# Four graph layers over eight graphs: layer 0 of the next graph between the two attention steps, its picks in the attention loop, its counts in the second step

## The chip, the cores and the metric

One core of a Trainium2 chip runs the whole program. The metric is the device time of one execution in microseconds (us); the median of several runs is compared.

## What is computed

For each of 8 graphs of 1024 nodes with 128 channels (`x`, 8x1024x128) and a 0/1 adjacency matrix (`adj`, 8x1024x1024, about one entry in 64 set), four layers follow each other, each added to its input and layer-normed:

```python
# layer 0: maximum over the first 25 neighbours, then a linear layer
scores = where(adj != 0, -arange(N), -inf); vals, idx = top_k(scores, 25)
agg = where(vals > -inf, x[idx], -inf).max(axis=2)
agg = where(degree <= 25, maximum(agg, 0), agg)
L0 = relu(concat([x, agg]) @ W + b)
# layers 1 and 2: z = x W (+ b); e = leaky_relu(s1[:, None] + s2[None, :], 0.2)
L12 = elu(softmax(where(adj > 0, e, -9e15)) @ z)
# layer 3: att = softmax((x Wq) x^T / sqrt(128) + (adj == 1 ? 0 : -1000))
for W, b in ((W0, b0), (W1, b1)): x = tanh(att @ (x W + b))
# each: x = layernorm(x + L(x))
```

## The kernel before

The nodes of a graph lie in T = 8 tiles of 128 rows. Five engines run programs of their own, written out by hand, each with a `graph(b)` for graph b in a loop of three passes over two graphs (0 to 5), then graphs 6 and 7; semaphores (`signal`) join them. An engine executes its program in order, so an instruction that waits holds all behind it. Work on graph b is interleaved with the preparation of graph b+1 and b+2.

Preparation of a graph's layer 0 has these parts. **Feed** (`feed`, `turn_adj`, `pack`): ScalarE converts a tile of `adj` to bf16 (`convert`, L438), TensorE transposes it into the PSUM bank `spare` (L625), ScalarE copies it to `adj_t` (`take_turned`, L453), and TensorE packs it for the lists (L635); a feed does a pair of tiles. **Lists**, on VectorE: `find_keys` and `find_members` turn a packed pair into the row numbers of each node's first 20 neighbours. **Gathers** (`gather`, L422), on GpSimd: 20 indirect DMAs for each tile into a ring of three buffers; tile t waits for the pooling of tile t-3. **Pooling** (`pool_tile`, L1010 and L1012), on VectorE: the maximum over a tile's 20 gathered rows. **Counts** (`count`, `take_count`): TensorE sums `adj_t` into running neighbour numbers in `spare` (L656, L658), ScalarE copies each to `running` (L460), eight of them for each half of the nodes. **Picks** (`make_hot`, `pick`, `max_pick`): for each of neighbours 21 to 25 and each half, ten in all, VectorE marks the entries of `running` equal to a number (`hot`, L1039, two halves), TensorE multiplies them with x (L670, into `spare`), and VectorE takes the maximum into `best_t` (L1050). The picks of a graph are numbered 0 to 9; a pick needs the maximum of the one before, since both use `spare`.

Graph b runs: layer 0 (transposes of x at L706 and of `isolated` at L784, projection L695, the pooled rows L795 and L799, norm), `gat` 1 and `gat` 2 (transposes L706; scores L716 to L723, reduced on VectorE from L1097; `row_gain` L503; `probs_t` L1114; heads L752 and L757; ELU; norm), and attention: transposes L706, queries L811, then a loop over eight tiles with logits (L834, L837), the row maximum (L1160), the exponential (L553), the reciprocal's diagonal (L1167), transposing matmuls (L850) and their copy (L560); the first step's product (L824), its tanh (L563) and projection (L695); the second step's product (L873), its tanh (L571), the addition (L1182) and the norm (`layer_norm`, L1079 last; `norm_half` on ScalarE, L486, norms tiles 4 to 7).

`SIDE` says at which place of VectorE's `graph(b)` which lists and poolings of a later graph stand, as (work, graphs ahead, pair or tile). `ATTENTION_PICKS` maps a tile of the attention loop to the pick that follows it. `FEED` maps a layer to (graphs ahead, pair) that is fed in it. Picks 0 and 1 of graph b+1 are in `gat` 1 of graph b, 2 and 3 in `gat` 2, 4 to 6 in the attention loop, 7 after the first step, 8 ahead of the second, 9 behind it, and then the eight counts of b+2, one by one between TensorE and ScalarE. The transposes of x for layer 0 of b+1 come after these. Graph 0 is prepared in a start-up ahead of the loop, with 24 picks and no other graph to run beside it.

## Time and profile before

| what | value |
|---|---|
| median of 3 runs | 2252.52 us (2237.07 to 2255.79) |
| profiled execution | 2239.21 us, its span 2237.4 us |
| TensorE matmul busy | 1708.1 us, 76% of the span |
| VectorE busy | 1498.5 us, 67% |
| GpSimd (indirect DMA) | 1265.2 us, 57% |
| ScalarE busy | 683.2 us, 31% |
| mean granted TensorE clock | 0.865 |

The span is from the first to the last instruction. Start-up, six graphs in the loop and two behind it share it; the windows view gives the engines' busy time between any two moments, the timeline gives single instructions in order with the idle time ahead of them and what ended it.

### The profile page before, as it was taken

The numbers are of one execution on the slowest core, as the hardware profiler recorded it, in microseconds if no ns is written. First come the engines' busy times: TensorE is split into PE (matmuls) and PEld (weight loads), VectorE is DVE, ScalarE is ACT, GpSimd is POOL, SyncE is SP. The second block draws the span as 40 slices with busy tenths as digits, with TensorE's granted clock in tenths as the row PEclk, the third lists the DMA queues.
The fourth block names the chain that finished last, engine by engine and source line by source line (L and its number), as shares of the span: only waits on it lengthen the run. The fifth ranks groups of instructions, "written<-read, shape, count | busy, mean of one in ns | idle before, by whom it ended". The sixth has DMA issues, their size and how long they took to land.

```text
span 2237.4 us, 28990 instructions
## 1 busy us (share of the span) xinstructions
PE 1708.1 (76%) x9486; PEld 1286.6 (58%) x9486; DVE 1498.5 (67%) x3602; ACT 683.2 (31%) x1372; POOL 1265.2 (57%) x1245
## 2 busy tenths in 40 slices
PE   4666687887679777797778786797878876795777
PEld 2444466565556556564655565565665655565655
DVE  6456686578866687677865788576865788655531
ACT  4100223423243222423334222433234232431242
POOL 5553576467744776547754776647764677544000
PEclk9987887997789888897889987898879987897889
DMA  4111122323222322313222322323223231212010
GB/s 142 48 32 47 56 69 62 102 61 107 68 70 67 101 75 59 104 58 89 69 74 81 88 89 60 87 75 88 69 62 102 60 106 50 74 47 62 1 57 10
DMA packets 76094, 158.15 MB, mean 71 GB/s; under 512 B 22685, under 2 KB 39978, under 8 KB 75946
## 3 DMA queue, kind: packets, MB, share of 16 engines
q0 software_dynamic: 39168, 80.29, 13.3%
q1 hardware_dynamic: 36778, 75.98, 10.4%
q8 instruction: 81, 1.33, 0.2%
q14 instruction: 67, 0.55, 0.1%
HBM read 151.99 MB, written 4.19 MB: 70 GB/s over the span
## 4 chain that ended last, share of the span: by engine, by line
PE 42%; DVE 28%; DVEq 10%; ACT 9%; issue 6%; POOL 3%; DMA 0%; POOLq 0%; ACTq 0%
PE spare L670 13%; DVEq L65 7%; PE big L757 6%; DVE probs_t L1114 5%; PE big L873 4%; PE side L850 4%; DVE pooled L1010 3%; PE big L834 3%; DVE hot L1039 3%; POOL gathered L422 3%; ACT adj_t L453 2%; PE spare L656 2%; PE spare L658 2%; ACT running L460 2%; DVE members L948 1%
## 5 line engine op out<-in xcount | busy, mean ns | idle before, releaser
L422 POOL DMA_INDIRECT gathered<-in_x_dram,rows x1224 | 1261.7, 1031 | 781.7 <-DVE pooled L1012 382.6
L670 PE MATMUL spare<-hot,x_part 128*128 128x512 f32 x1504 | 441.2, 454 | 70.6 <-DVE best_t L1050 45.3
L670 PEld LDWEIGHTS spare<-hot,x_part 128*128 128x128 f32 x1504 | 328.7, 224 | 158.4 <-DVE best_t L1050 53.4
L1010 DVE TENSOR_REDUCE pooled<-gathered 128x128 f32<-128x2560 f32 (+1 forms) x64 | 278.5, 4351 | 23.8 <-DMA gathered<-in_x_dram,rows 20.6
L1039 DVE TENSOR_SCALAR hot<-running 128x2048 fp32r<-128x2048 bf16 x188 | 224.7, 1228 | 77.9 <-PE spare L670 77.1
L757 PEld LDWEIGHTS big<-values,probs_t 128*128 128x128 f32 x2048 | 258.5, 206 | 9.6 <-issue 1.6
L757 PE MATMUL big<-values,probs_t 128*128 128x129 f32 x2048 | 261.5, 290 | 0.0
L1160 DVE TENSOR_REDUCE neg_max<-big 128x1 f32<-128x1024 f32 x64 | 77.5, 1220 | 188.6 <-PE big L837 188.6
L1114 DVE SCALAR_TENSOR_TENSOR probs_t<-row_gain,col_gain,adj_t 128x1024 f32<-128x1024 f32 x128 | 158.2, 1305 | 22.9 <-ACT row_gain L503 22.9
L834 PE MATMUL big<-xt,row_gain 128*128 128x512 f32 x256 | 132.4, 643 | 49.2 <-ACT adj_less L447 34.9
L460 ACT CAST running<-spare 128x512 bf16<-128x512 f32 x128 | 75.0, 586 | 299.9 <-PE spare L658 299.9
L625 PE MATMUL spare<-ident_bf,adj_bf 128*128 128x128 bf16 x512 | 47.5, 248 | 131.4 <-ACT adj_t L453 109.8
L850 PEld LDWEIGHTS side<-recip_diag,work 128*128 128x128 f32 x1024 | 123.8, 193 | 34.5 <-issue 29.7
L553 ACT ACTIVATE work<-big,neg_max 128x1024 f32<-128x1024 f32 x64 | 71.3, 1114 | 212.2 <-DVE neg_max L1160 212.2
L850 PE MATMUL side<-recip_diag,work 128*128 128x128 f32 x1024 | 127.2, 277 | 10.8 <-ACT probs_t L560 10.4
L453 ACT COPY adj_t<-spare 128x1024 bf16<-128x1024 bf16 x64 | 66.3, 1036 | 205.1 <-PE spare L625 204.9
L625 PEld LDWEIGHTS spare<-ident_bf,adj_bf 128*128 128x128 bf16 x512 | 37.5, 111 | 141.3 <-issue 132.3
L873 PEld LDWEIGHTS big<-values,probs_t 128*128 128x128 f32 x1024 | 115.5, 192 | 1.4 <-ACT values L494 0.9
L873 PE MATMUL big<-values,probs_t 128*128 128x128 f32 x1024 | 115.7, 275 | 0.7 <-ACT values L494 0.7
L824 PE MATMUL big<-probs_t,values 128*128 128x512 f32 x256 | 113.8, 592 | 0.0
L524 ACT ACTIVATE work<-big,recip 128x128 f32<-128x128 f32 x128 | 53.3, 416 | 173.5 <-DVE recip L1123 173.5
L834 PEld LDWEIGHTS big<-xt,row_gain 128*128 128x128 f32 x256 | 48.7, 202 | 91.1 <-issue 88.3
(155 smaller groups left out, 2314.7 us busy)
## 6 DMA issues: line engine op xcount, KB each, us to landing
adj_in<-in_adj_dram SPq DMA_DIRECT2D x128, 512.0 KB, 3.6
gathered<-in_x_dram,rows POOLq DMA_INDIRECT x1224
xs<-in_x_dram SPq DMA_DIRECT2D x8, 512.0 KB, 4.5
out_dram<-xs SPq DMA_DIRECT2D x8, 512.0 KB, 3.3
w_sb<-in_L_gnn_W_dram SPq DMA_DIRECT2D x1, 128.0 KB
w_sb<-in_L_gnn_W_dram SPq DMA_DIRECT2D x2, 64.0 KB
probs_t<-in_L_gnn_W_dram SPq DMA_DIRECT2D x1, 64.0 KB
gat_w<-in_L_gnn_W_dram SPq DMA_DIRECT2D x1, 64.0 KB
```

Source lines behind the costliest of these rows:

```text
L65: self.settle()
L422: rows_gathered[t % RING].raised_by(pool.indirect_dma_start(out=gathered[:, t % RING, k * C:(k + 1) * C], out_offset=None, in_=x_rows, in_ ...
L460: count_taken.raised_by(nc.scalar.copy(running[h][:, j, :], spare[:, :]))
L670: last = nc.tensor.matmul(spare[:, :], x_parts[part][:, m, :], hot[c][:, j, :], start=(m == 0 and part == 0), stop=(m == T - 1 and part == ...
L757: last = nc.tensor.matmul(heads[:, t, 0:C + 1], probs_t[:, j, t * P:(t + 1) * P], values[:, j, :], start=False, stop=(j == T - 1), skip_gr ...
L824: last = nc.tensor.matmul(low[:, halves[h]], values[:, m, 0:C], probs_t[:, m, halves[h]], start=(m == 0), stop=(m == T - 1))
L834: nc.tensor.matmul((low, high)[t % 2][:, half], queries[:, t * P:(t + 1) * P], xt[:, half], start=True, stop=False, skip_group_check=True)
L850: last = nc.tensor.matmul(side_t[:, m, :], work[:, (t - 2) % 3, m * P:(m + 1) * P], recip_diag[:, t % 2, :], start=True, stop=True)
L873: last = nc.tensor.matmul(low_t[:, t, :], probs_t[:, m, t * P:(t + 1) * P], values[:, m, 0:C], start=(m == 0), stop=(m == T - 1))
L1010: link(nc.vector.tensor_reduce(pooled[:, t, :], gathered[:, t % RING, 0:n * C].rearrange("p (k c) -> p c k", k=n), AX.X, ALU.max))
L1039: hot_ready.raised_by(nc.vector.tensor_scalar(hot[c][:, :, :], running[h][:, per * c:per * (c + 1), :], float(2 * (gathered_slots(b) + s) ...
L1114: gat_probs.raised_by(nc.vector.scalar_tensor_tensor(out=probs_t[:, j, :], in0=row_gain[:, :], scalar=col_gain[:, j:j + 1], in1=adj_t[slot ...
```

## The change

Layer 0 of graph b+1 becomes a function `sage`, called in `graph(b)` between the projection of the first step and the product of the second; graph 0's is called in the start-up. Its transposes go to the PSUM tensor `side`, its projection to `high`, and the rows of `isolated` are transposed in bf16 into `spare`. Picks 3 to 8 follow tiles 1 to 6 of the attention loop, pick 9 the first step, picks 0 to 2 stand in `gat` 1 and 2. The counts of b+2 stand behind the tiles of the second step, and ScalarE takes four of them, and for the second half also norms tiles 4 to 7 of layer 0, ahead of each last tanh. The feed of pair 1 moves ahead of the projection, that of pair 2 (layer 0's) to just before the second step, its `pack` behind it. Lists and poolings move as `SIDE` says; a place "tile t" is at the end of tile t's turn on VectorE. The last layer's norm gets buffers and signals of its own (`last_scale`, `last_normed`); `take_xt` of layer 1 waits for `last_normed` in place of layer 0's. `members` now shares the memory of `keys`. SyncE loads tiles 4 to 7 of b+2's `adj` in one run at the end of graph b. The start-up has a third feed and both lists of graph 1's first two pairs. The core of the diff:

```diff
-FIRST_TILES = 12
+FIRST_TILES = 14
 FIRST_POOL = {3: 0, 7: 1, 11: 2, 15: 3, 19: 4, 23: 5}
-FIRST_LISTS = 16
-FIRST_FEEDS = {13: 0, 17: 1}
-ATTENTION_PICKS = {2: 4, 4: 5, 6: 6}
-FEED_PLACE = {0: 0, 1: 1, 2: 2, 3: 7}
+FIRST_LISTS = {13: (0, 0), 14: (1, 0), 17: (0, 1), 20: (1, 1)}
+FIRST_FEEDS = {11: 0, 15: 1, 19: 2}
+ATTENTION_PICKS = {1: 3, 2: 4, 3: 5, 4: 6, 5: 7, 6: 8}
+
 FEED = {0: (1, 2), 1: (1, 3), 2: (2, 0), 3: (2, 1)}
-SIDE = {"layer 0": [("keys", 1, 1)],
-        "gat 1": [("members", 1, 1)],
-        "gat 1 heads": [("keys", 1, 2), ("pool", 1, 0)],
+FEED_PLACE = {1: 0, 2: 1, 3: 6, 0: 7}
+SIDE = {"gat 1": [],
+        "gat 1 heads": [("pool", 1, 0), ("keys", 1, 2)],
         "gat 2": [("members", 1, 2)],
         "gat 2 heads": [("keys", 1, 3), ("pool", 1, 1)],
         "attention": [("members", 1, 3), ("pool", 1, 2)],
-        "steps": [("pool", 1, 3), ("keys", 2, 0), ("members", 2, 0), ("pool", 1, 4)],
-        "last step": [("pool", 1, 5)],
-        "end": [("pool", 1, 6), ("pool", 1, 7)]}
+        "tile 1": [("pool", 1, 3)],
+        "tile 4": [("pool", 1, 4)],
+        "tile 7": [("pool", 1, 5)],
+        "steps": [("keys", 2, 0), ("members", 2, 0), ("pool", 1, 6)],
+        "last step": [("pool", 1, 7)],
+        "end": [("keys", 2, 1), ("members", 2, 1)]}
...
-        isolated = [sb(f"isolated{i}", [P, T]) for i in range(2)]
+        isolated = [sb(f"isolated{i}", [P, T], BF16) for i in range(2)]
...
-        pooled_t = probs_t[:, 0, :]
+        pooled_t = row_gain
...
+            def sage(b):
                 take_xt(b, 0)
                 act.wait_ge(iso_turned.sem, iso_turned.at(b, 1))
-                iso_ready.raised_by(nc.scalar.copy(iso_row[:, :], side[0:1, :]))
-                feed(b, slot, 0, 0, in_loop)
-                feed(b, slot, 0, 1, in_loop)
-                norm_half(b, slot, 0)
+                iso_ready.raised_by(nc.scalar.copy(iso_row[:, :], iso_turn))
...
+                feed(b, slot, 3, 0, in_loop)
+                feed(b, slot, 3, 1, in_loop)
                 take_xw(b, 1, high_t)
-                feed(b, slot, 3, 0, in_loop)
+                if exists(b, 1, B, in_loop):
+                    sage(b + 1)
+                if exists(b, 2, B, in_loop):
+                    feed(b + 1, 1 - slot, 0, 0, in_loop)
+                    feed(b + 1, 1 - slot, 0, 1, in_loop)
                 act.wait_ge(att_tanh.sem, att_tanh.at(b, 2))
                 act.wait_ge(xw_ready.sem, xw_ready.at(b, 4))
                 for h in range(2):
                     tiles = slice(HALF * h, HALF * h + HALF)
+                    if exists(b, 2, B, in_loop):
+                        for j in range(HALF * h, HALF * h + HALF):
+                            take_count(b + 2, 0, j)
+                    if h == 1 and exists(b, 1, B, in_loop):
+                        norm_half(b + 1, 1 - slot, 0)
                     act.wait_ge(att_heads.sem, att_heads.at(b, 2 + h + 1))
                     att_tanh.raised_by(nc.scalar.activation(head[:, tiles, :], low_t[:, tiles, :], ACT.Tanh))
-                feed(b, slot, 3, 1, in_loop)
                 norm_half(b, slot, 3)
-                if exists(b, 2, B, in_loop):
-                    for j in range(T):
-                        take_count(b + 2, 0, j)
...
+            def sage(b, slot):
+                pe.wait_ge(x_loaded[slot].sem, x_loaded[slot].at(b, 2 - slot))
+                turn_x(b, slot, 0)
+                pe.wait_ge(rows_ready.sem, rows_ready.at(b, PAIRS))
+                for t in range(T):
+                    last = nc.tensor.transpose(iso_turn[:, t * P:(t + 1) * P], isolated[slot][:, t:t + 1],
+                                               ident_bf[:, :])
+                iso_turned.raised_by(last)
+                add_bias(high_t, 0)
+                pe.wait_ge(xt_ready.sem, xt_ready.at(b, 2))
+                project(high_t, w0_sb[:, 0, :], range(T), True)
+                for h in range(2):
+                    pe.wait_ge(rows_pooled.sem, rows_pooled.at(b, 4 * h + 4))
...
+                    pooled_turned.raised_by(last)
+                for h in range(2):
+                    pe.wait_ge(pooled_t_ready.sem, pooled_t_ready.at(b, h + 1))
+                    for t in range(HALF * h, HALF * h + HALF):
+                        last = nc.tensor.matmul(high_t[:, t, :], pooled_t[:, t * P:(t + 1) * P], w0_sb[:, 1, :],
+                                                start=False, stop=True, skip_group_check=True)
+                    sage_psum.raised_by(last)
...
+                if layer == 2 and exists(b, 1, B, in_loop):
+                    spare_maxed(b + 1, 0)
+                    pick(b + 1, 1)
+                    spare_maxed(b + 1, 1)
...
-                if layer == 1:
-                    if exists(b, 1, B, in_loop):
-                        spare_maxed(b + 1, 0)
-                        feed(b, slot, layer, in_loop)
-                        spare_turned(b + 1, T - 1)
-                        pick(b + 1, 1)
+                if layer == 1 and exists(b, 1, B, in_loop):
+                    spare_counted(b + 1, 0)
+                    feed(b, slot, layer, in_loop)
+                    spare_turned(b + 1, T - 1)
+                    pick(b + 1, 0)
                 elif exists(b, 1, B, in_loop):
                     spare_counted(b + 1, 1)
-                    feed(b, slot, layer, in_loop)
                     if exists(b, 2, B, in_loop):
+                        feed(b, slot, layer, in_loop)
                         spare_turned(b + 2, 1)
-                    pick(b + 1, 3)
+                    pick(b + 1, 2)
...
-                    spare_maxed(b + 1, 6)
-                    pick(b + 1, 7)
+                    spare_maxed(b + 1, 8)
+                    pick(b + 1, 9)
+                    spare_maxed(b + 1, 9)
+                feed(b, slot, 3, in_loop)
                 add_bias(high_t, 3)
...
+                pe.wait_ge(xw_ready.sem, xw_ready.at(b, 4))
+                if exists(b, 2, B, in_loop):
+                    spare_turned(b + 2, 3)
                 if exists(b, 1, B, in_loop):
-                    spare_maxed(b + 1, 7)
-                    pick(b + 1, 8)
-                pe.wait_ge(xw_ready.sem, xw_ready.at(b, 4))
-
+                    sage(b + 1, 1 - slot)
+                if exists(b, 2, B, in_loop):
+                    pe.wait_ge(iso_ready.sem, iso_ready.at(b + 1, 1))
+                    for t in (4, 5):
+                        turn_adj(b + 2, slot, t)
+                    spare_turned(b + 2, 5)
                 for t in range(T):
...
                     if t % HALF == HALF - 1:
                         att_heads.raised_by(last)
-                if exists(b, 1, B, in_loop):
-                    spare_maxed(b + 1, 8)
-                    feed(b, slot, 3, in_loop)
                     if exists(b, 2, B, in_loop):
-                        spare_turned(b + 2, 3)
-                    pick(b + 1, 9)
-                    if exists(b, 2, B, in_loop):
-                        spare_maxed(b + 1, 9)
-                        for j in range(T):
-                            count(b + 2, slot, 0, j)
+                        count(b + 2, slot, 0, t)
+                if exists(b, 2, B, in_loop):
+                    pack(b + 2, slot, 2)
...
-                if picks and layer == 1:
-                    split_x(b + 1, 1 - slot)
-                    make_hot(b + 1, 0)
-                elif picks:
-                    max_pick(b + 1, 1)
-                    make_hot(b + 1, 2)
+                if picks and layer == 2:
+                    max_pick(b + 1, 0)
+                    make_hot(b + 1, 1)
...
-                if picks:
-                    max_pick(b + 1, 2 * layer - 2)
-                    make_hot(b + 1, 2 * layer - 1)
+                if picks and layer == 1:
+                    split_x(b + 1, 1 - slot)
+                    make_hot(b + 1, 0)
+                elif picks:
+                    max_pick(b + 1, 1)
+                    make_hot(b + 1, 2)
...
+                    if f"tile {t}" in SIDE:
+                        side_work(b, slot, f"tile {t}", in_loop)
                 side_work(b, slot, "steps", in_loop)
                 if picks:
-                    max_pick(b + 1, 7)
-                    make_hot(b + 1, 8)
+                    max_pick(b + 1, 9)
                 side_work(b, slot, "last step", in_loop)
                 if picks:
-                    max_pick(b + 1, 8)
-                    make_hot(b + 1, 9)
+                    sage(b + 1, 1 - slot)
...
-                    half_stats(slot, h)
-                layer_norm(slot)
-                if picks:
-                    max_pick(b + 1, 9)
+                    half_stats(slot, h, True)
+                layer_norm(slot, True)
                 side_work(b, slot, "end", in_loop)
```

## Rows read from the trace of the kernel before

**Rows 1.** The page's chain that ended last, shares of the span by engine.

```profile
PE 42%; DVE 28%; DVEq 10%; ACT 9%; issue 6%; POOL 3%; DMA 0%; POOLq 0%; ACTq 0%
```

**Rows 2.** Windows, one graph each: start:end, length, busy (count) by engine, PE clock, DMA.

```profile
906.51:1162.49 255.98, 203.68 (x1158) 154.07 (x1156) 183.90 (x449) 84.89 (x170) 163.10 (x161) 0.86 0.27 79
1162.49:1421.91 259.42, 203.66 (x1157) 154.69 (x1156) 184.27 (x449) 84.89 (x170) 163.12 (x161) 0.86 0.26 78
```

**Rows 3.** Windows of stages, columns as in rows 2; the last from the start-up.

```profile
906.51:933.78 27.27, 20.14 (x81) 12.04 (x80) 16.80 (x41) 12.85 (x19) 12.71 (x13) 0.87 0.39 111
946.20:958.65 12.45, 11.80 (x61) 8.40 (x60) 6.03 (x9) 5.26 (x7) 0.54 (x1) 1.00 0.26 88
958.65:979.77 21.12, 21.07 (x87) 12.14 (x86) 17.55 (x46) 4.73 (x6) 6.02 (x7) 1.00 0.06 16
979.77:1063.08 83.31, 64.54 (x395) 47.87 (x394) 61.40 (x159) 24.13 (x46) 63.56 (x64) 0.84 0.30 88
1063.08:1100.84 37.76, 28.15 (x205) 25.93 (x204) 32.57 (x74) 12.19 (x36) 28.92 (x30) 0.82 0.26 79
1100.84:1162.49 61.65, 46.21 (x277) 39.29 (x275) 43.51 (x112) 19.44 (x50) 41.69 (x41) 0.81 0.21 61
1030.25:1041.20 10.95, 9.38 (x59) 7.24 (x58) 8.28 (x26) 5.06 (x10) 8.20 (x10) 0.82 0.46 150
983.94:987.15 3.21, 2.59 (x19) 1.97 (x18) 3.19 (x1) 1.17 (x3) 2.30 (x4) 1.00 0.14 41
877.30:890.61 13.31, 13.31 (x110) 12.37 (x109) 5.44 (x4) 3.52 (x6) 5.38 (x6) 1.00 0.10 26
971.03:982.54 11.51, 11.51 (x33) 5.92 (x32) 10.16 (x49) 1.25 (x3) 8.18 (x9) 1.00 0.16 47
1048.61:1050.51 1.90, 1.67 (x8) 1.56 (x8) 1.82 (x3) 1.29 (x4) 1.51 (x2) 0.50 0.14 35
164.66:168.42 3.76, 1.65 (x33) 1.41 (x33) 0.00 (x0) 2.32 (x3) 1.89 (x2) 0.85 0.20 52
```

**Rows 4.** Timeline of TensorE, attention loop: start, us, line, operation, count, idle before.

```profile
923.74 3.75 PE L834 MATMUL big<-xt,row_gain 128*128 128x512 f32 x4 [4.97 <-ACT adj_less L447]
...
946.20 1.88 PE L834 MATMUL big<-xt,row_gain 128*128 128x512 f32 x4
...
954.88 3.94 PE L670 MATMUL spare<-hot,x_part 128*128 128x512 f32 x16
...
979.77 0.80 PE L670 MATMUL spare<-hot,x_part 128*128 128x512 f32 x1
```

**Rows 5.** Timeline of VectorE, attention loop and steps.

```profile
922.83 0.40 DVE L1167 TENSOR_SCALAR recip_diag<-ident,recip 128x128 f32<-128x128 f32 x1
...
948.55 1.22 DVE L1160 TENSOR_REDUCE neg_max<-big 128x1 f32<-128x1024 f32 x1 [6.06 <-PE big L837]
...
950.98 2.35 DVE L1039 TENSOR_SCALAR hot<-running 128x2048 fp32r<-128x2048 bf16 x2
...
982.54 4.58 DVE L1010 TENSOR_REDUCE pooled<-gathered 128x128 f32<-128x2560 f32 x1
```

**Rows 6.** Groups by line on GpSimd: busy us, mean ns, idle before by releaser.

```profile
L422 POOL DMA_INDIRECT gathered<-in_x_dram,rows x1224 | 1261.7, 1031 | 781.7 <-DVE pooled L1012 382.6 <-issue 382.4 <-DVE rows L997 16.7
```

**Rows 7.** Timeline of TensorE in the start-up: two of the 14 picks after a wait.

```profile
75.11 5.54 PE L670 MATMUL spare<-hot,x_part 128*128 128x512 f32 x16 [2.17 <-DVE best_t L1048]
...
150.72 3.93 PE L670 MATMUL spare<-hot,x_part 128*128 128x512 f32 x16 [2.17 <-DVE best_t L1050]
```

**Rows 8.** Timeline of VectorE from the second step to the next layer 1.

```profile
1010.07 0.69 DVE L1182 TENSOR_TENSOR xs<-xs,xt 128x512 f32<-128x512 f32 x1 [5.43 <-ACT xt L571]
...
1015.76 1.10 DVE L1079 TENSOR_SCALAR xs<-xs,moments,rstd 128x128 f32<-128x128 f32 x4
...
1058.20 1.22 DVE L1097 TENSOR_REDUCE top_score<-big 128x1 f32<-128x1024 f32 x1
```

**Rows 9.** Timeline of ScalarE, the last layer's norm.

```profile
1015.87 1.65 ACT L486 ACTIVATE xs<-xs,offset,rstd 128x128 f32<-128x128 f32 x4 [3.13 <-DVE offset L1075]
```

More of the change, by code:

```diff
@@ L173, in build_graph_layers @@
         top_bit = sb("top_bit", [P, GROUP, 2, TOP], I32)
-        members = sb("members", [P, 2, GROUP, TOP])
+        members = keys[:, :, 0:GROUP * TOP].rearrange("p i (g k) -> p i g k", g=GROUP)
         top_members = sb("top_members", [P, 2, TOP])
@@ L372, in _ @@
                 load_next(0, t)
-            for t in range(6):
+            for t in range(T):
                 load_next(1, t)
@@ L466, in feed @@
                     if part == 0:
-                        convert(b + ahead, (slot + ahead) % 2, pair, b, FEED_PLACE[layer])
+                        convert(b + ahead, (slot + ahead) % 2, pair, b - 1 if layer == 0 else b, FEED_PLACE[layer])
                     else:
@@ L607, in _ @@
                 take_count(0, 1, j)
-            first_feed(1, 0)
-            first_feed(1, 1)
+            for pair in range(3):
+                first_feed(1, pair)
             for j in range(T):
                 take_count(1, 0, j)
+            sage(0)
+            norm_half(0, 0, 0)
             with act.Fori(0, LOOPED // 2) as two:
@@ L699, in turn_x @@
             def turn_x(b, slot, layer):
+                dst = side if layer == 0 else low
+                if layer == 1 and not (isinstance(b, int) and b == 0):
+                    pe.wait_ge(att_tanh.sem, att_tanh.at(b, 0))
                 for h in range(2):
@@ L781, in graph @@
-                turn_x(b, slot, 0)
-                pe.wait_ge(rows_ready.sem, rows_ready.at(b, PAIRS))
-                for t in range(T):
-                    last = nc.tensor.transpose(side[0:1, t * P:(t + 1) * P], isolated[slot][:, t:t + 1],
-                                               ident[:, :])
-                iso_turned.raised_by(last)
-                pe.wait_ge(xt_ready.sem, xt_ready.at(b, 2))
-                add_bias(low_t, 0)
-                project(low_t, w0_sb[:, 0, :], range(T), True)
```

119 lines of the change are left out of this document (52 added, 67 removed).

## The prediction

> **What bounds the kernel now.** I read the page, then the windows by graph and by stage, then the timelines of TensorE (PE), VectorE (DVE) and ScalarE (ACT) over one graph. The chain that ended last spends 42% on PE and 28% on DVE, with a further 10% on DVE's queue [rows 1]: no engine is the bound alone, the two hand work to each other. A graph in mid-kernel takes 256.0 us, or 259.4 us when the loop branch lies in it, and in both PE is busy 203.7 us and DVE 184 us [rows 2]. So 52 us of PE idleness per graph are what an order of work can win or lose. Cut into stages [rows 3], counted from A, the start of the transposes ahead of graph b's attention (906.51), the time goes: A to the end of the attention loop's first pick 27.3; then 12.45 for each pair of tiles with one pick; 21.1 from the last pick to the end of the first step; 83.3 from there through picks 7 and 8, the second step, a feed, pick 9, the counts and layer 0 until `row_gain` of the next layer 1; 37.8 until the transposes of layer 2; 61.7 for layer 2. The 12.45 stretch has PE busy 11.8 at the full clock; the 83.3 stretch has it busy only 64.5 at a granted 0.84. The change attacks the second and loads the first.
>
> **The change, attention loop.** Picks go from every second tile (2, 4, 6) to tiles 1 to 6. In program order a pick of tile t needs logits(t) on PE, then on DVE the row max, reciprocal, diagonal, the maximum of the previous pick, then the first half of `hot`. With a pick in every tile nothing is prepared ahead, and this round trip is the tile's period. From the end of a pick (946.20 on PE): row max starts at 948.55, 2.35 later; `hot` starts at 950.98, 2.43 later; one of its two halves takes 1.2 of the 2.35; the pick takes 3.9 [rows 4, 5]. Sum 9.9 us a tile. PE's own work in it is 7.9 (11.8 busy for two tiles and a pick, less 3.9, is 3.95 a tile; plus the pick 3.9) [rows 3], so PE stands 2.0 us in every such tile. Tiles 3 to 6: 39.6, where two pairs of 12.45 took 24.9 less the part in the first stretch: +14.8 us.
>
> First stretch: pick 3 in tile 1 fits into the 5.0 us that PE waited for `adj_less` [rows 4]. But pooling of tile 3 (4.9 with its scaling) now stands on DVE behind the diagonal at 923.2 [rows 5], so the row max of tile 2 starts at 928.1, `hot` at 930.5, pick 4 at 931.8 and ends at 935.7: 29.2 after A, +1.9. Last stretch: pooling of tile 5 stands ahead of DVE's last reciprocal and diagonal. After the last pick, `hot` is done 7.2 later, the pooling 4.9 later, the diagonal 0.5 later: 12.6. PE wanted it at 9.3. The first step ends 3.3 later than now. The pooling of tile 4 is free: the DVE gap between `hot` and the next row max is 5.05, the pooling 4.9. The loop gains 20 us in length (73.3 to 93.2), for three picks of 3.9.
>
> **What the clock adds.** After a wait of 2.17 us in the start-up, picks took 5.54 in some places and 3.93 in others, seven of 14 each way, of which two are shown [rows 7]; the long form is a stretch at 1.2 GHz. So I put 0.8 us on each of the four new 2.0 us gaps, and 1.6 each on the 4.4 us gap ahead of pick 4 and the 3.3 us gap ahead of the last diagonal: 6.4 us. The Trainium skill ("TensorE: Matmul & The Clock Gate", section "A second HAM failure mode: psum-queue depth-cycling") states that short but frequent idling between groups of matmuls makes the clock oscillate and costs throughput. The start-up rows agree; by it the upper end below is the right one, by the loop's rows of now (1.00 granted) the lower.
>
> **The change, tail.** From the end of the first step, on PE: pick 9, 4.2, as pick 7 in its place now [rows 4]; wait until DVE has done two lists (11.5) and the pooling of tile 6 (5.0) and can take the maximum, 1.5 (0.7 if PE is late by the clock); the feed 3.8; projection with its copies 3.2 [rows 3]; layer 0 of b+1, 9.1 to 9.5 (10.95 now; bf16 transposes of `isolated` and no second round trip save 1.5 to 1.9) [rows 3]; transposing tiles 4 and 5, 3.5 (a feed without its pack); the second step with a count behind each tile: 2.22 a tile as in layer 2 now [rows 3], 17.3 until the last head. Sum 42.6. ACT then takes the last count (1.1 after the head) and the second half of layer 0's norm (1.65) before the last tanh (0.6) [rows 9], so the residual add starts 3.3 after the head; the add, statistics and norm take 6.8 [rows 8]. Then DVE does both lists of pair 1 of b+2 (place "end"), 11.5 [rows 3], while PE waits, first because `pack` needs the keys read, then for the scores. Scores to `row_gain` 4.9 (1058.20 to 1063.08) [rows 3, 8]. So the last head to `row_gain` is 26.5, and the tail 69.1, 14.2 less than 83.3. The counts (11.7 us alone now) and layer 0's norm are covered; the last norm and the lists are uncovered in their place.
>
> **Layers 1 and 2.** In layer 1, PE starts the heads 4 us earlier, as no pick is ahead of them, but the ELU waits on DVE: `split_x` (1.9) [rows 3] replaces a maximum (0.7), +1.2. Layer 2 keeps its order with other pick numbers: 0.
>
> **Gathers.** Each takes 1261.7/1224 busy plus 0.31 issue: 1.34 us, 27 us a tile, 215 a graph [rows 6]. Tiles 5, 6, 7 run after the pooling of tile 2 (A+13.6), so tile 7 ends at A+95. The pooling of tile 7 is wanted at A+99. Hidden, with 4 us to spare.
>
> **Sum.** Without a clock term: 93.2+69.1+37.8+1.2+61.7 = 263.0 against 256.0, +7.0 a graph. With it (6.4 in the loop, 1.6 on the second step's start, less 0.4 of overlap): +14.6. I take 11.5, nearer the upper end, as the two longer gaps nearly always cost. Six full graph-to-graph passages: 69. Start-up: a third feed with a slow pick behind it (3.8+1.7), two more lists, half hidden (3.5), layer 0 shorter by 1, layer 1 of graph 0 starts without `split_x` and `members` ahead of it (-2.8), +1.2: about +6. The passage to the last graph has no counts, lists or feed: -1 plus the clock's 5, +4. Total +79 us on the profiled execution's own 2239.2: 2318. The median of the runs shown is 2252.5, 13 us over it; with half of that, 2325 us.
>
> **Rivals.**
> (a) Slower, as above: +7 to +14.6 a graph, 2283 to 2345. Chance 0.62.
> (b) Slower by more: the gathers stretch, pooling 7 is late by up to 8 us a graph, or the clock stays low through the loop: 2345 to 2400. For it: only 4 us of slack. Against: the slack grows whenever PE is late. Chance 0.08.
> (c) No difference: the tail gives back what the loop takes, because the lists of "end" lie beside PE's own path (L716, L720 at the low clock, the branch) and the gaps cost no clock: +0 to +3 a graph, 2230 to 2275. Chance 0.16.
> (d) Faster: the tile's period is PE's own 7.9 and not the round trip. Then four tiles save 8.0 and the first and last stretch 5.2: 263.0-13.2 = 249.8, six times -6 and start-up +6: about 2215. It decides if PE's gap ahead of a pick in tiles 3 to 6 is below 0.9 us. For it: the pick 4 to 6 now wait for nothing. Against: now they have two tiles' time for one `hot`. Chance 0.14.
> So faster by over 1% 0.13, within 1% 0.17, slower by over 1% 0.70 (1% is about what a measurement of this kernel can tell). The range 2255 to 2360 leaves out (d) and the ends of (b).
>
> **What would show it.** Right: DVE's `hot` releasing PE's picks in tiles 2 to 6, with 2 us gaps and picks 9.9 us or more apart; PE waiting 3 us for `recip_diag` ahead of the last transposing matmuls; after the second step PE idle some 12 us with `pack` released by DVE's `keys`; DVE's top score starting straight after `rows`; a passage of 263 to 271 us with DVE's busy time unchanged. Wrong: picks 8 us apart, or a passage under 257; gathers releasing the pooling of tile 7 would speak for (b). My weakest terms are the clock and the start-up.

## The result, and the profile after

Slower: 2323.5 us median (2318.0 to 2332.0) against 2247.2 for the kernel before on the same chip, a ratio of 1.034 [1.032, 1.037]. The forecast was 2325, with 0.70 on slower. The profiled execution has a span of 2320.9 where the one before had 2237.4: 83.5 us more. They lie as follows. The start-up until the first attention is 8.1 longer. The six passages (from A of one graph to A of the next, A being the start of the transposes ahead of its attention) take 273.2, 269.6, 266.4, 276.2, 266.5 and 265.8 instead of 256 and 259 in turn: +17.0, +10.3, +10.4, +16.9, +10.5, +10.0. The one to the last graph takes 0.5 more.

From the page, the shares of the chain by engine, and its rows on two groups of TensorE, the picks and the transposing matmuls of attention (busy, mean ns | idle before, most of it by whom):

```profile
PE 47%; DVE 30%; DVEq 9%; ACT 8%; issue 6%; POOL 0%; ACTq 0%; POOLq 0%
...
L685 PE MATMUL spare<-hot,x_part 128*128 128x512 f32 x1504 | 452.9, 463 | 131.4 <-DVE hot L1052 82.1
...
L859 PE MATMUL side<-recip_diag,work 128*128 128x128 f32 x1024 | 136.3, 290 | 21.8 <-DVE recip_diag L1184 20.1
```

The same two groups in the kernel before:

```profile
L670 PE MATMUL spare<-hot,x_part 128*128 128x512 f32 x1504 | 441.2, 454 | 70.6 <-DVE best_t L1050 45.3
...
L850 PE MATMUL side<-recip_diag,work 128*128 128x128 f32 x1024 | 127.2, 277 | 10.8 <-ACT probs_t L560 10.4
```

TensorE's idle time ahead of picks grew by 60.8 us over the whole program, that ahead of the transposing matmuls by 11.0. The 3% that GpSimd had in the chain of before [rows 1] is gone. The windows (columns as in [rows 2]): passage 2 to 3; passage 3 to 4; then stages of passage 2 to 3, namely the four tiles with picks 5 to 8, from there to the end of the first step, on to `row_gain`, on to the next A:

```profile
941.90:1208.30 266.40, 203.59 (x1158) 159.72 (x1157) 183.60 (x449) 84.49 (x170) 162.71 (x161) 0.86 0.26 75
1208.30:1484.50 276.20, 209.01 (x1157) 162.61 (x1156) 183.36 (x449) 84.74 (x170) 164.68 (x161) 0.84 0.25 73
...
978.80:1018.10 39.30, 33.41 (x154) 24.73 (x155) 21.55 (x25) 9.79 (x13) 30.46 (x30) 0.96 0.30 87
1018.10:1039.80 21.70, 18.79 (x65) 10.71 (x64) 19.88 (x56) 3.87 (x6) 15.50 (x15) 0.92 0.18 50
1039.80:1108.62 68.82, 49.04 (x352) 40.06 (x351) 37.27 (x132) 23.70 (x46) 41.59 (x44) 0.84 0.30 86
1108.62:1208.30 99.68, 74.99 (x474) 66.19 (x473) 76.87 (x187) 31.68 (x86) 55.85 (x56) 0.78 0.20 58
```

No work was added: PE 203.59 and DVE 183.60 busy, against 203.68 and 183.90 in [rows 2]. All 10.4 us that this passage is longer are idleness of TensorE. The first step ends 97.9 after A (73.9 before), `row_gain` is there 166.7 after A (156.6 before), and the rest takes 99.7 (99.4): the loop lost 24.0, the tail won 13.9.

The loop, on TensorE (picks 4 to 8 and the last transposing group), then on VectorE (one tile, and the end):

```profile
967.25 5.50 PE L685 MATMUL spare<-hot,x_part 128*128 128x512 f32 x16 [3.88 <-DVE hot L1052]
...
978.82 3.92 PE L685 MATMUL spare<-hot,x_part 128*128 128x512 f32 x16 [2.15 <-DVE hot L1052]
...
988.63 3.92 PE L685 MATMUL spare<-hot,x_part 128*128 128x512 f32 x16 [1.95 <-DVE hot L1052]
...
998.44 3.92 PE L685 MATMUL spare<-hot,x_part 128*128 128x512 f32 x16 [1.96 <-DVE hot L1052]
...
1008.26 5.54 PE L685 MATMUL spare<-hot,x_part 128*128 128x512 f32 x16 [1.96 <-DVE hot L1052]
...
1026.10 3.41 PE L859 MATMUL side<-recip_diag,work 128*128 128x128 f32 x16 [2.86 <-DVE recip_diag L1184]
```

```profile
1004.55 1.23 DVE L1177 TENSOR_REDUCE neg_max<-big 128x1 f32<-128x1024 f32 x1 [5.02 <-PE big L846]
...
1006.38 0.69 DVE L1063 TENSOR_TENSOR best_t<-best_t,spare 128x512 f32<-128x512 f32 x1 [0.16 <-issue]
1006.98 2.36 DVE L1052 TENSOR_SCALAR hot<-running 128x2048 fp32r<-128x2048 bf16 x2
...
1020.69 4.49 DVE L1023 TENSOR_REDUCE pooled<-gathered 128x128 f32<-128x2560 f32 x1
...
1025.76 0.29 DVE L1184 TENSOR_SCALAR recip_diag<-ident,recip 128x128 f32<-128x128 f32 x1
```

Picks stand 9.8 us apart, and PE waits for `hot` ahead of each. Read the two together: VectorE idles 5.02 for the next logits, from 999.5 to 1004.6. The last pick is finished at 1002.4, yet its maximum is not taken then: only behind the row maximum does VectorE do what the next pick needs. Two engines wait for each other by turns.

The tail, on TensorE and VectorE:

```profile
1044.45 0.61 PE L640 MATMUL spare<-ident_bf,adj_bf 128*128 128x128 bf16 x8 [0.96 <-DVE best_t L1063]
...
1049.66 3.57 PE L710 MATMUL big<-w_sb,xt 128*128 128x128 f32 x16
1053.91 1.09 PE L725 MATMUL side<-ident,xs 128*128 128x128 f32 x8 [0.68 <-ACT values L501]
...
1093.69 0.61 PE L650 MATMUL packed<-pack_w,adj_t 128*128 128x32 bf16 x16 [11.24 <-DVE keys L981]
```

```profile
1044.13 4.47 DVE L1023 TENSOR_REDUCE pooled<-gathered 128x128 f32<-128x2560 f32 x1
...
1085.13 0.69 DVE L1199 TENSOR_TENSOR xs<-xs,xt 128x512 f32<-128x512 f32 x1 [8.75 <-ACT xt L588]
...
1103.56 0.25 DVE L1010 TENSOR_SCALAR rows<-row_f,row_base 128x40 uint32<-128x40 f32 x1
1103.71 1.22 DVE L1109 TENSOR_REDUCE top_score<-big 128x1 f32<-128x1024 f32 x1
```

Pooling 7 (1044.13) waits for nothing, and its reader starts 9 us behind its end: the gathers are hidden. VectorE idles 8.75 ahead of the residual add, and does the lists (11.5) behind the norm, where all wait for them. In the passages of +17 the same stretch of TensorE runs slow. Here in graph 3 are the last transposing group of the loop, the projection of the first step, the projection of layer 0 and the start of the second step:

```profile
1292.40 3.78 PE L859 MATMUL side<-recip_diag,work 128*128 128x128 f32 x16 [2.88 <-DVE recip_diag L1184]
...
1317.20 3.78 PE L710 MATMUL big<-w_sb,xt 128*128 128x128 f32 x16
...
1325.52 3.78 PE L710 MATMUL big<-w_sb,xt 128*128 128x128 f32 x16
...
1336.01 3.66 PE L889 MATMUL big<-values,probs_t 128*128 128x128 f32 x16 [1.10 <-ACT adj_t L457]
```

At the full clock the last three take 2.05 each and the first 1.95. In graphs 0 and 3 the first step ends 99.5 to 99.7 after A and the second begins 127.8 after A; in the others 97.9 and 122.8.

### The profile page after: what moved, and what is told of

It reads as the page before. It is cut to its first block, busy times and chain, and to the rows that moved or that the text cites. A ratio compares the mean times of both kernels' runs of the same rounds, so it can differ in the third digit from the quotient of the medians.

```text
span 2320.9 us, 29051 instructions
## 1 busy us (share of the span) xinstructions
PE 1731.7 (75%) x9486; PEld 1334.3 (57%) x9486; DVE 1495.1 (64%) x3602; ACT 681.2 (29%) x1372; POOL 1266.9 (55%) x1245
## 4 chain that ended last, share of the span: by engine, by line
PE 47%; DVE 30%; DVEq 9%; ACT 8%; issue 6%; POOL 0%; ACTq 0%; POOLq 0%
PE spare L685 15%; PE big L795 6%; DVEq L65 6%; PE big L889 5%; DVE probs_t L1126 5%; DVE pooled L1023 5%; DVE hot L1052 4%; PE big L833 4%; PE big L843 3%; ACT adj_t L457 3%; DVE keys L961 2%; DVE neg_max L1177 2%; PE big L710 2%; PE side L859 2%; PE spare L640 2%
## 5 line engine op out<-in xcount | busy, mean ns | idle before, releaser
L685 PE MATMUL spare<-hot,x_part 128*128 128x512 f32 x1504 | 452.9, 463 | 131.4 <-DVE hot L1052 82.1
L685 PEld LDWEIGHTS spare<-hot,x_part 128*128 128x128 f32 x1504 | 336.0, 228 | 228.6 <-DVE hot L1052 76.5
L795 PEld LDWEIGHTS big<-values,probs_t 128*128 128x128 f32 x2048 | 270.7, 214 | 10.3 <-issue 2.5
L795 PE MATMUL big<-values,probs_t 128*128 128x129 f32 x2048 | 273.7, 298 | 0.0
L1126 DVE SCALAR_TENSOR_TENSOR probs_t<-row_gain,col_gain,adj_t 128x1024 f32<-128x1024 f32 x128 | 156.6, 1294 | 22.9 <-ACT row_gain L510 22.9
L859 PEld LDWEIGHTS side<-recip_diag,work 128*128 128x128 f32 x1024 | 132.7, 205 | 42.2 <-DVE recip_diag L1184 26.8
L859 PE MATMUL side<-recip_diag,work 128*128 128x128 f32 x1024 | 136.3, 290 | 21.8 <-DVE recip_diag L1184 20.1
L843 PE MATMUL big<-xt,row_gain 128*128 128x512 f32 x256 | 121.5, 597 | 24.0 <-ACT adj_less L451 10.6
L889 PEld LDWEIGHTS big<-values,probs_t 128*128 128x128 f32 x1024 | 124.7, 196 | 14.0 <-ACT adj_t L457 7.7
L889 PE MATMUL big<-values,probs_t 128*128 128x128 f32 x1024 | 126.3, 279 | 7.3 <-ACT adj_t L457 6.6
L1199 DVE TENSOR_TENSOR xs<-xs,xt 128x512 f32<-128x512 f32 x16 | 11.1, 692 | 131.5 <-ACT xt L588 131.5
```

Of the source, the lines that this page charges most:

```text
L685: last = nc.tensor.matmul(spare[:, :], x_parts[part][:, m, :], hot[c][:, j, :], start=(m == 0 and part == 0), stop=(m == T - 1 and part == ...
L795: last = nc.tensor.matmul(heads[:, t, 0:C + 1], probs_t[:, j, t * P:(t + 1) * P], values[:, j, :], start=False, stop=(j == T - 1), skip_gr ...
L843: nc.tensor.matmul((low, high)[t % 2][:, half], queries[:, t * P:(t + 1) * P], xt[:, half], start=True, stop=False, skip_group_check=True)
L859: last = nc.tensor.matmul(side_t[:, m, :], work[:, (t - 2) % 3, m * P:(m + 1) * P], recip_diag[:, t % 2, :], start=True, stop=True)
L889: last = nc.tensor.matmul(low_t[:, t, :], probs_t[:, m, t * P:(t + 1) * P], values[:, m, 0:C], start=(m == 0), stop=(m == T - 1))
L1126: gat_probs.raised_by(nc.vector.scalar_tensor_tensor(out=probs_t[:, j, :], in0=row_gain[:, :], scalar=col_gain[:, j:j + 1], in1=adj_t[slot ...
```

## Experiments

"After A" below counts as above. Each ratio is to the kernel before, run beside the variant on the same chip (medians 2243.9, 2243.5 and 2241.3 us on three chips), and the brackets hold its 95% interval. The line numbers are those of each variant's own kernel and differ by a few.

**The order inside a tile of the loop.** The maximum of the last pick and the next `hot` go ahead of the row maximum. Nothing else moves.

```diff
 for t in range(T + 1):
+    if picks and t - 1 in ATTENTION_PICKS:
+        max_pick(b + 1, ATTENTION_PICKS[t - 1])
+        make_hot(b + 1, ATTENTION_PICKS[t - 1] + 1)
     if t < T:
         dve.wait_ge(logits_psum.sem, ...)       # row max
     ...                                         # reciprocal, diagonal
-    if picks and t - 1 in ATTENTION_PICKS:
-        max_pick(b + 1, ATTENTION_PICKS[t - 1])
-        make_hot(b + 1, ATTENTION_PICKS[t - 1] + 1)
```

> The changed kernel, but in a tile's turn of the attention loop VectorE takes the previous pick's maximum and makes the next hot ahead of the row maximum, not behind the diagonal. Theory (the tile's period is the round trip TensorE logits, VectorE row maximum, diagonal, maximum, hot, TensorE pick): the pick is released some 4 us after the previous one, before TensorE is through with logits and transposes, so the gaps of 1.95 us in tiles 3 to 6 and part of the 3.9 us gap in tile 2 go, and the slow picks with them; picks stand 7.9 to 8.2 us apart in place of 9.8; 10 to 12 us less a graph, 2323 becomes 2240 to 2260. Rival (the loop is TensorE's own work and the clock): picks stay 9.8 apart, 2315 to 2325. Rival (gathers next): picks at 8 apart, but the pooling of tile 7 then waits for the gathers, half of it given back, about 2285.

Measured: 2244.8 us (2242.1 to 2248.9), 1.0014 [0.9992, 1.0035] of the kernel before. This one order takes back the whole net loss: the passages are 256.1 and 259.3 again. Timeline of both engines:

```profile
953.36 3.92 PE L685 MATMUL spare<-hot,x_part 128*128 128x512 f32 x16
...
961.38 3.96 PE L685 MATMUL spare<-hot,x_part 128*128 128x512 f32 x16 [0.17 <-DVE hot L1052]
...
1000.98 0.69 PE L640 MATMUL spare<-ident_bf,adj_bf 128*128 128x128 bf16 x8 [2.03 <-DVE best_t L1063]
...
1012.59 4.54 DVE L1023 TENSOR_REDUCE pooled<-gathered 128x128 f32<-128x2560 f32 x1 [11.86 <-DMA gathered<-in_x_dram,rows]
```

Picks are 7.6 to 8.0 apart, none longer than 4.0, and the first step ends 81.0 after A, 16.9 earlier, where the theory had 10 to 12. But `row_gain` comes only 10.4 earlier (156.3), so the time met its range with two parts missed against each other, and the wait that the second rival named is there too. The last two rows show what stands where the other 6.5 went: TensorE now waits 2.03 for a maximum that stands behind pooling 6, its projection runs slow behind that (3.78), and pooling 7 waits 11.86 for its gathers. Of the 6.5, 4.9 lie ahead of the second step, and the rest in it (19.0 for 17.3). Which of the two holds it is tried further down.

**The lists in VectorE's gaps.** Keys ahead of the first residual add, members between the two adds.

```diff
-        "end": [("keys", 2, 1), ("members", 2, 1)]}
+        "second 0": [("keys", 2, 1)],
+        "second 1": [("members", 2, 1)],
+        "end": []}
...
 for h in range(2):
+    side_work(b, slot, f"second {h}", in_loop)
     dve.wait_ge(att_tanh.sem, att_tanh.at(b, 2 + h + 1))
```

> The changed kernel, but the keys of pair 1 stand on VectorE between layer 0's norm and the first residual addition, the members between the two additions, in place of both behind the last norm. Theory: VectorE's 11.5 us of lists fit into its idle 6.1 and 8.8 us beside the second step; TensorE's pack and transposes move ahead of the last norm; then its own scores (xt, L758, L762) set the time, so not 11.5 but 4 to 5 us a graph are won, more where the loop branch lies: 2285 to 2300. Rival (the lists are wholly on the path): 11.5 us times six, about 2255. Rival (they are covered anyway): 2318 to 2325.

Measured: 2298.4 us, 1.024 [1.018, 1.030]. Like against like, `row_gain` comes 5.4 earlier (graph 0: 173.1 to 167.7; graph 1: 169.3 to 163.9), and these passages are 3.8 and 6.3 shorter. So about half of the 11.5 us of lists was removable by place alone. Three graphs had the slow tail here (second step at 127.7 to 127.9), two in the changed kernel.

**The loop's half of the change alone.** The kernel before, with picks 4 to 9 in tiles 1 to 6 and poolings 3 and 4 in the loop; layer 0, counts and feed stay behind.

```diff
-ATTENTION_PICKS = {2: 4, 4: 5, 6: 6}
+ATTENTION_PICKS = {1: 4, 2: 5, 3: 6, 4: 7, 5: 8, 6: 9}
...
-        "steps": [("pool", 1, 3), ("keys", 2, 0), ("members", 2, 0), ("pool", 1, 4)],
+        "tile 1": [("pool", 1, 3)],
+        "tile 4": [("pool", 1, 4)],
+        "steps": [("keys", 2, 0), ("members", 2, 0)],
```

> The kernel before with one part of the change: picks 4 to 9 in tiles 1 to 6 of the attention loop, the poolings of tiles 3 and 4 in the loop; layer 0, the counts, the feeds and the lists stay where they were. Theory (round trip): the loop is 18 to 22 us longer, and the stretch behind the first step loses picks 7, 8 and 9 with their gaps, 4.2+8.6+6.3 = 19 us less 1.5: 0 to +4 us a graph, 2245 to 2275. Rival (a pick in the loop costs TensorE its 3.9 us only): the loop is 12 us longer, 6 us a graph won, 2200 to 2215.

Measured: 2288.0 us, 1.020 [1.014, 1.025]; 262.8 to 263.0 a graph, +6.9. The direction was right, the size missed. The first step ends 19.4 later, as the round trip says, and two picks gone from between the steps win 11.4. But pick 9, 5.5 long behind the second step, wins 1.3. Timeline behind the second step:

```profile
1041.06 1.65 ACT L488 ACTIVATE xs<-xs,offset,rstd 128x128 f32<-128x128 f32 x4 [2.89 <-DVE offset L1068]
...
1043.23 0.61 PE L658 MATMUL spare<-adj_t,count_rest 128*128 128x512 bf16 x1 [4.60 <-ACT running L462]
```

TensorE waits 4.60 for ScalarE, whose first count cast stands behind its half of the norm. That pick had lain almost wholly beside other work.

**Feed and counts moved too, layer 0 left behind.** On top of the last: the feed of layer 3 ahead of the projection, a count behind each tile of the second step.

```diff
+                feed(b, slot, 3, in_loop)
+                if exists(b, 2, B, in_loop):
+                    spare_turned(b + 2, 3)
                 add_bias(high_t, 3)
...
+                        count(b + 2, slot, 0, t)
...
-                        for j in range(T):
-                            count(b + 2, slot, 0, j)
```

> The kernel before with six picks in the attention loop (2288.0 us) and, on top, the second half of the change's work on TensorE: the feed of layer 3 ahead of the projection and the counts inside the second step, layer 0 left where it was, behind the attention. Theory: TensorE's stretch behind the second step gets about 11 us shorter (the counts end 10.7 us after they start, held by ScalarE's casts), but VectorE, which has two poolings (9.6 us) and a pair's keys there, is then the one that is late: layer 0 waits for it and only 4 to 5 us are won, against some 6 added by counts and feed in the steps; no gain, 2280 to 2305 us. Rival, TensorE alone sets the end there: 11 won against 3.4 of counts inside the steps, 2230 to 2250 us.

Measured: 2347.9 us, 1.045 [1.040, 1.051], the slowest of all: 273.0 a graph. Theory and rival both missed, the rival in sign.

```profile
1035.47 0.62 PE L627 MATMUL spare<-ident_bf,adj_bf 128*128 128x128 bf16 x8 [1.73 <-ACT adj_bf L440]
...
1087.35 2.08 PE L801 MATMUL big<-w_sb,probs_t 128*128 128x128 f32 x8 [9.16 <-DVE probs_t L1135]
```

That VectorE would be the late one behind the second step was right: TensorE waits 9.16 for it, and its 8 matmuls then take 2.08 where they took 1.16 in the run above. Ahead of that it has already waited 6.41 for ScalarE's copy of the transposes of x, which stands behind ScalarE's half of the last norm. The win there is 0.5 (second step's end to `row_gain`: 51.9 after 52.4), not 4 to 5. And the second step starts 8.3 later: the feed takes 4.4 there and first waits 1.73 for ScalarE's conversions with nothing to cover them, and the 16 matmuls of the projection take 3.74. The counts make the second step itself 2.8 longer. Added in this order, the parts of the change are, in us a graph: picks in the loop +6.9, feed and counts +10, and the remainder -6.6. The remainder is layer 0 between the steps with the lists at the end, and all else that differs (the places of poolings 5 to 7, the picks of `gat` 1 and 2); it was not run alone, and in the changed kernel pick 9 covers the feed's first wait, so the +10 would not be the same there.

**Pooling 5 behind the last diagonal.**

```diff
-        "tile 7": [("pool", 1, 5)],
+        "tile 8": [("pool", 1, 5)],
```

> The changed kernel with one thing moved: the pooling of tile 5 (4.9 us on VectorE) stands behind the last diagonal of the attention loop and not ahead of it. In the changed kernel TensorE waits 2.86 us for that diagonal, and 0.96 us later on for the maximum of pick 9, which VectorE takes only behind pooling 5, the lists of pair 0 and pooling 6. Theory: the move shifts the wait and removes nothing, since VectorE's chain to that maximum (diagonal, pooling, lists, pooling) has the same length in either order: the first step ends about 2.9 us earlier (97.9 to 95.0 after the start of the graph), the wait for the maximum grows from 1.0 to about 3.8, and the second step starts no earlier (122.8); if the longer wait lowers the granted clock of the projection behind it, as in graphs 0 and 3, it starts about 5 later. 2320 to 2350 us. Rival, the stall is a cost of its own as the prediction booked it (3.3 a graph): 2295 to 2305.

Measured: 2305.6 us (2305.2 to 2307.9), 1.027 [1.022, 1.032]. Below the range that the theory gave, and near the upper end of the rival's, yet not by the rival's way. The first step ends 93.4 after A, 4.5 earlier, and the second starts at 122.7, not earlier:

```profile
1036.71 1.01 PE L640 MATMUL spare<-ident_bf,adj_bf 128*128 128x128 bf16 x8 [4.84 <-DVE best_t L1063]
...
1042.32 3.71 PE L710 MATMUL big<-w_sb,xt 128*128 128x128 f32 x16
...
1048.80 2.05 PE L710 MATMUL big<-w_sb,xt 128*128 128x128 f32 x16
```

The wait of 0.96 is now 4.84: the stall moved. Passages 2 to 3 and 4 to 5 take 266.4 as they did. The 17.5 us that the span lost are the passages 0 to 1 and 3 to 4, which kept the full clock (266.4 and 269.5, -6.8 and -6.7), and the last, -3.8.

**ScalarE's norm of layer 0 ahead of its last four counts** (`norm_half(b + 1, ...)` moved up by one statement).

> The changed kernel with ScalarE's 1.65 us of normalising layer 0 placed ahead of its last four count casts and not behind them. The prediction put that 1.65 whole on the way from the last head to the scores. Theory: the second hyperbolic tangent starts 1.65 us earlier and with it the residual add, the lists behind it and the row gain, 1.6 us in each of six graphs: 2308 to 2314 us, or some 7 to 14 less where graphs 0 and 3 keep the full clock as they did in the run with pooling 5 moved. Rival, ScalarE has room there or the casts hold TensorE instead: no change, 2318 to 2325 us.

Measured: 2319.1 us (2314.5 to 2320.4), 1.033 [1.031, 1.036]: not to be told from the changed kernel. `row_gain` does come 1.3 earlier (165.4), and the passage still takes 266.2 to 266.5. Behind layer 1 TensorE waits longer and then runs its pick slower, here against the run with pooling 5 moved, whose `row_gain` is at 166.6. First this run, in graph 2:

```profile
1132.07 1.01 PE L640 MATMUL spare<-ident_bf,adj_bf 128*128 128x128 bf16 x8 [10.60 <-ACT adj_t L457]
...
1134.42 6.19 PE L685 MATMUL spare<-hot,x_part 128*128 128x512 f32 x16
```

Then the other:

```profile
1132.07 1.01 PE L640 MATMUL spare<-ident_bf,adj_bf 128*128 128x128 bf16 x8 [8.74 <-ACT adj_t L457]
...
1134.42 5.57 PE L685 MATMUL spare<-hot,x_part 128*128 128x512 f32 x16
```

The times agree by chance, as A is 935.90 here and 934.80 there. So the longer wait still ends 1.1 us earlier after A (196.2 against 197.3). What is won goes behind it, in matmuls that run slower: the pick above ends 0.5 earlier after A, and by the counts of layer 2 the two are level. Why they run slower stays open.

**Are the gathers hidden in the changed kernel?** Pooling 2 goes ahead of the members of pair 3, which frees the buffer for tile 5's gathers sooner.

```diff
-        "attention": [("members", 1, 3), ("pool", 1, 2)],
+        "attention": [("pool", 1, 2), ("members", 1, 3)],
```

> The changed kernel with the pooling of tile 2 ahead of the members of pair 3, as in the run beside it, and nothing else. Theory, by the prediction's step that the gathers are hidden here (pooling 7 ends 9 us ahead of the transposes that read it): graphs 1, 2, 4 and 5 pass in the same 266 to 270 us each, 2317 to 2326 us, or 7 to 14 less where graphs 0 and 3 keep the full clock. Rival, the gathers already hold the changed kernel: 5 us less in each of six graphs, 2285 to 2295 us.

Measured: 2315.2 us (2312.1 to 2322.0), 1.032 [1.029, 1.035]; passages 273.1, 269.7, 266.3, 269.4, 269.9, 265.4. Graph 3's is 6.8 shorter, since its tail kept the full clock; no other is shorter by more than 0.4. So the rival falls; hidden they are.

**A version that beats both, and what bounds it.** First the loop's order, the lists in the gaps and the norm together:

> The changed kernel with both repairs of e1 and e2, and ScalarE's half of layer 0's norm ahead of the four last counts and not behind them. Theory: 11 and 4.5 us a graph, and 1.7 more from the last tanh: 2195 to 2225, below the kernel before. Rival (gathers next: three tiles of 27 us behind the pooling of tile 2 and the pooling of tile 7 ahead of layer 0): layer 0 waits for the pooling of tile 7, 2235 to 2260. Rival (clock): 2290 or more.

Measured: 2204.0 us (2203.4 to 2204.2), 0.983 [0.977, 0.988]; 249.4 a graph, `row_gain` at 149.8, 16.9 earlier than in the changed kernel, where the three moves alone brought 10.4, 5.4 and 1.3. Then two moves on it, each alone and both: the maximum of pick 9 ahead of pooling 6, and pooling 2 early as above.

```diff
-        "steps": [("keys", 2, 0), ("members", 2, 0), ("pool", 1, 6)],
-        "last step": [("pool", 1, 7)],
+        "steps": [("keys", 2, 0), ("members", 2, 0)],
+        "last step": [("pool", 1, 6), ("pool", 1, 7)],
```

> The version with the loop's order mended and the lists in the gap (2204.0 us), with the maximum of pick 9 taken ahead of the pooling of tile 6 and not behind it. There TensorE waits 2.04 us for that maximum, behind it 16 matmuls of the projection take 3.78 us where they take 2.05 at the full clock, and VectorE then waits 11.8 us for the gathers of tile 7, whose pooling ends 0.8 us ahead of the transposes that read it. Theory: the gathers are now the bound of this passage, so TensorE comes to those transposes some 5 us earlier and waits there; the second step starts as before (110.7 after the start of the graph), 2198 to 2206 us. Rival, the wait of 2 us and the low clock behind it are what sets the end: the second step starts near 105.5, 2165 to 2175 us.

> The version with the loop's order mended and the lists in the gap (2204.0 us) with the second of the two further moves alone: pooling of tile 2 ahead of the members of pair 3, maximum of pick 9 left behind the pooling of tile 6. The first move alone brought nothing (2203.1), both together 2156.1. Theory: two things end together there, TensorE's own work at the low clock behind its wait of 2.04 us (the projection's second half ends 0.4 us behind pooling 7) and the gathers of tile 7, so this move alone brings nothing either: 2197 to 2206 us, second step at 110.7 after the start of the graph. Rival, the gathers alone were the bound and the earlier maximum was worth nothing: 2156 to 2165 us.

> The kernel of the run beside it (maximum of pick 9 ahead of pooling 6), and also the pooling of tile 2 ahead of the members of pair 3 ahead of the attention loop, which frees the buffer for the gathers of tile 5 about 6 us sooner; GpSimd waits 12.4 us for it there and then issues gathers without a pause until tile 7 is done. Theory, gathers as the bound: those of tile 7 land some 5 to 6 us sooner, and now the earlier maximum pays: second step near 105.5 after the start of the graph, 2165 to 2185 us. Rival, gathers are not what holds it: the same time as the run beside it.

Measured: maximum first 2203.1 us, 0.981 [0.976, 0.986]; pooling 2 early 2199.2, 0.980 [0.978, 0.983], which won only in the passage to the last graph (213.0 to 206.2); both 2156.1 (2155.2 to 2156.7), 0.960 [0.956, 0.965], the fastest of all. Neither move is worth anything in a middle graph alone, both together 7 us in each. The rows of TensorE's transposes of `pooled` (L744) and of pooling 7, first with the maximum moved alone:

```profile
990.14 0.61 PE L642 MATMUL spare<-ident_bf,adj_bf 128*128 128x128 bf16 x8 [0.96 <-DVE best_t L1065]
...
1002.82 4.51 DVE L1025 TENSOR_REDUCE pooled<-gathered 128x128 f32<-128x2560 f32 x1 [8.09 <-DMA gathered<-in_x_dram,rows]
...
1007.81 0.66 PE L744 MATMUL side<-ident,pooled 128*128 128x128 f32 x4 [3.61 <-DVE pooled L1027]
```

pooling 2 early alone:

```profile
991.08 0.61 PE L642 MATMUL spare<-ident_bf,adj_bf 128*128 128x128 bf16 x8 [2.03 <-DVE best_t L1065]
...
1004.54 3.78 PE L712 MATMUL big<-w_sb,xt 128*128 128x128 f32 x16
...
1009.11 1.29 DVE L1158 TENSOR_TENSOR row_gain<-side,best_t 128x512 f32<-128x512 f32 x2 [7.60 <-PE side L744]
```

and both:

```profile
973.73 0.61 PE L642 MATMUL spare<-ident_bf,adj_bf 128*128 128x128 bf16 x8 [0.96 <-DVE best_t L1065]
...
980.19 4.54 DVE L1025 TENSOR_REDUCE pooled<-gathered 128x128 f32<-128x2560 f32 x1 [1.87 <-DMA gathered<-in_x_dram,rows]
...
985.33 2.05 PE L712 MATMUL big<-w_sb,xt 128*128 128x128 f32 x16
987.21 1.04 PE L744 MATMUL side<-ident,pooled 128*128 128x128 f32 x8
```

In the first TensorE waits for the gathers; in the second it has them and is itself late by a slow clock; in the third neither. Two bounds of nearly equal length lay side by side, and a test that lifts one shows nothing. (What the expectation of the second run calls the projection's second half is the projection of layer 0.) The second step starts 105.4 to 105.9 after A, as the theory for both moves said, but the time fell below its 2165: the second step itself takes 17.3 for 19.0, at the full clock, and the passage to the last graph 206.3 for 213.0.

## Why the prediction was right

**The loop: right in mechanism and size.** Predicted 9.9 a tile, measured 9.8, TensorE busy 7.9 in it; pick 4 ends 30.9 after A (29.2 plus 1.6 for the clock); wait ahead of the last diagonal 2.86 for 3.3. The run with the order mended shows the cause, since there the period is TensorE's own, and in the kernel before with picks in the loop alone the first step ends 19.4 later. It also shows what rival (d) rested on: it could not come true with the order as written, and with the mended one its 2215 was too low, because pooling 6, the gathers and the slow clock behind them took back some 6.5 us a graph.

**The clock in the loop: 4.7, where 6.4 was booked.** Pick 4, pick 8 and the last transposes ran slow, 1.6, 1.6 and 1.5 us over. The picks of tiles 3 to 5 kept 3.92 in spite of their 2 us gaps, and so it is in each of the six graphs: one of the four picks behind such gaps ran slow, where half a pick's loss was booked on each. The prediction counted the first step's end by the start of pick 9, 93.2 without a clock term; counted so it came at 97.4, 4.2 more: 4.7 of clock, less 0.5 of shorter rounds and a shorter wait. The Trainium skill ("TensorE: Matmul & The Clock Gate", section "A second HAM failure mode: psum-queue depth-cycling") says that short, frequent idling makes the clock oscillate. The trace agrees in kind, but by single events (one of the four picks behind 2 us gaps) and not as a steady cost.

**The tail: 69.1 predicted, 69.4 measured** (from the start of pick 9, as predicted; 68.8 from the end of the first step), but with two terms off against each other, which is luck. Projection with copies took 5.2 where 3.2 was booked (slow clock), layer 0 took 7.3 (1053.91 to 1061.16) where 9.1 to 9.5 was booked. The wait for the maximum was 0.96 for 1.5, the feed 4.25 for 3.8. The turns (3.5), the second step (17.3) and the stretch from the last head to `row_gain` (26.5, measured 26.6) came as worked out, with the 11.24 us wait for `keys` and the top score straight behind `rows`.

**The norm's 1.65 on the path: right up to `row_gain`, not beyond.** Moved away, it brought `row_gain` forward by 1.3 and the kernel by nothing that could be measured.

**Layers 1 and 2:** +1.2 booked, +0.3 measured (layer 1 +0.6, the rest taken back in layer 2).

**Gathers hidden: right, but the slack was counted to the wrong end.** GpSimd's last issue for tile 7 was predicted to end 95 after A and ended at 96.0; pooling 7 was wanted at 99 and started at 102.2. So 6.2 us lie between them where 4 were predicted. The prediction left out the landing: in the runs where pooling 7 waits for its gathers it starts 1.5 us behind the end of GpSimd's last issue. And it left out the 9 us from the end of pooling 7 to its reader. As predicted, the slack grew with TensorE's lateness, and went once the loop was mended.

**What the sum missed.** The four ordinary passages came at +10.0 to +10.5, within the +7 to +14.6 and under the 11.5 taken. Two came at +17, 6.7 more: 1.7 in the loop, where the transposes behind the last diagonal and the start of the first step's product ran slow, 3.3 in projection and layer 0, and 1.6 at the start of the second step. That is a clock term for the tail, which the prediction left out but for 1.6. Start-up +8.1 for +6 (its terms were not tried by a run), passage to the last graph +0.5 for +4. These misses cancel in part: 75.1+8.1+0.5 is 83.7, the prediction's 69+6+4 was 79. That 2325 stands so near 2323.5 is in part luck. The prediction added 79 to the profiled 2239.2 and then 6.5 for the runs' median. The kernel before came at 2247.2 over ten runs, so the medians differ by 76.3, while the two profiled executions differ by 83.5.

## What to carry to other kernels

Before filling a gap of one engine with work whose input another engine prepares in program order, write down the round trip: if the preparation stands behind a wait for the next step's result, the filled work sets the period, and putting the preparation ahead of that wait can give all of it back (here the ratio to the kernel before went from 1.034 to 1.001). When a single move wins nothing, look at what was about to end at the same moment; try it together with the move that lifts that one. Time won ahead of a wait that stays is no time won, however clearly it shows at the first milestone (here the 4.5 us of pooling 5).

## What was unexpected of the hardware

Length of a wait did not tell how slow TensorE ran behind it. Behind 0.96 us the 16 matmuls of the first step's projection took 3.57 and the 16 of layer 0's projection 2.05 (graph 2), but 3.78 and 3.78 in graph 3 behind the same 0.96; behind 2.03, 3.78 and 3.78; behind 4.84, 3.71 and 2.05. Some 7 us a graph hang on it, so two graphs more or less are 14 us of the kernel: of the first six graphs two ran their tail slow in the changed kernel, three with the lists moved, one with the norm moved, one with pooling 2 early, none with pooling 5 moved. The sign comes ahead of the tail. In all seven of these slow graphs (second step 127.6 to 128.1 after A) the 16 transposing matmuls behind the last diagonal had taken 3.78 or 3.79; in the other seventeen graphs of these four kernels they took 3.65 at most, behind the same wait of 2.9; and with pooling 5 moved that wait is gone. What picks the graphs stays open.
